# Gathers written out with fixed addresses, and one-hots made four chunks at a time, in a graph network's edge sums

## The diff under test

GpSimd's loop becomes straight code: one gather after the other, with a constant in its one wait, and the indices read from the list itself. ScalarE's index copies and their semaphore go. VectorE makes four one-hots in one instruction, behind the last add of each quad. The weighting of the one-head sum and of the router's sum becomes one instruction for four chunks; the four-head graph sum's stays in single chunks. TensorE waits once for a quad's one-hots, or for its weights.

```diff
-            freed = pool.alloc_register(f"freed{n}")
-            pool.reg_mov(freed, summed_at + 1 - RING)
-            with pool.Fori(0, turns) as i:
-                for u in range(RING):
-                    pool.wait_ge(c.indexed.sem, index_at + i * RING + (u + 1))
-                    pool.wait_ge(c.summed.sem, freed)
-                    pool.reg_add(freed, freed, 1)
-                    nc.gpsimd.indirect_dma_start(
-                        out=g[:, u, :], out_offset=None, in_=table,
-                        in_offset=bass.IndirectOffsetOnAxis(ap=idx[:, u:u + 1], axis=0)).then_inc(c.gathered[u], 16)
+            for k in range(chunks):
+                if k >= RING:
+                    pool.wait_ge(c.summed.sem, summed_at + k + 1 - RING)
+                nc.gpsimd.indirect_dma_start(
+                    out=g[:, k % RING, :], out_offset=None, in_=table,
+                    in_offset=bass.IndirectOffsetOnAxis(ap=slots.src[:, k:k + 1], axis=0)).then_inc(c.gathered[k % RING], 16)
...
-            def onehot(k, u):
-                nv.tensor_scalar(oh[:, u, :], c.iota[:, 0:P], slots.place[:, bass.ds(k, 1)], None,
+            def onehots(k, u):
+                nv.tensor_tensor(oh[:, u:u + QUAD, :], mid(c.iota[:, 0:P], QUAD), last(slots.place[:, bass.ds(k, QUAD)], P),
                                  ALU.is_equal).then_inc(c.onehots.sem, 1)
...
-                        renew(0)
                         v.wait()
...
                         for u in range(1, QUAD):
                             add_up(u)
-                            renew(u)
+                        renew()
...
-                                nv.tensor_scalar(oh[:, u, :], oh[:, u, :], e[:, q, u % QUAD, 0:1], None, ALU.mult).then_inc(c.weighted.sem, 1)
+                        elif heads > 1:
+                            gq = g[:, QUAD * q:QUAD * q + QUAD, :]
+                            gv = gq[:, :, 0:width].rearrange("p q (h c) -> p q h c", h=heads)
+                            pv = gq[:, :, width:width + heads].unsqueeze(3).broadcast_to([P, QUAD, heads, C])
+                            nv.tensor_tensor(gv, gv, pv, ALU.mult).then_inc(c.weighted.sem, 1)
+                        else:
+                            oq = oh[:, QUAD * q:QUAD * q + QUAD, :]
+                            nv.tensor_tensor(oq, oq, last(e[:, q, :, 0], P), ALU.mult).then_inc(c.weighted.sem, 1)
...
-                        act.wait_ge(c.gathered[u], gathered_at + i * 16 + 16)
-                        nc.scalar.copy(idx[:, u:u + 1], slots.src[:, bass.ds(i * RING + (u + RING), 1)]).then_inc(c.indexed.sem, 1)
```

More of the change, by code:

```diff
@@ L618, in gather_sum @@
     opening = QUAD if heads else 0
-    index_at, gathered_at, onehot_at = c.indexed.base, c.gather_base, c.onehots.base
+    gathered_at, onehot_at = c.gather_base, c.onehots.base
     summed_at, added_at, ready_at, weighted_at = c.summed.base + opening, c.added.base + opening, c.ready.base, c.weighted.base
@@ L623, in gather_sum @@
         nc.sbuf_tensor(f"g{n}", [P, RING, W], F32) as g, nc.sbuf_tensor(f"oh{n}", [P, RING, P], F32) as oh,
-        nc.sbuf_tensor(f"idx{n}", [P, RING], I32) as idx, nc.sbuf_tensor(f"ohT{n}", [P, 2, QUAD, P], F32) as oht,
+        nc.sbuf_tensor(f"ohT{n}", [P, 2, QUAD, P], F32) as oht,
         nc.sbuf_tensor(f"e{n}", [P, QUADS, QUAD, HEADS], F32) as e, nc.sbuf_tensor(f"e2{n}", [P, QUADS, QUAD, HEADS], F32) as e2,
@@ L679, in _ @@
                 side.vector_step(dve, 0, 0, j)
-            for u in range(RING - opening):
-                onehot(u, u)
+            for u in range(0, RING - opening, QUAD):
+                onehots(u, u)
             if heads:
@@ L696, in add_up, with renew @@
                         add(k0 + u, u, tiles[QUAD * q + u])
-                    def renew(u):
-                        onehot(k0 + (u + RING), (QUAD * q + u - opening) % RING)
+                    def renew():
+                        onehots(k0 + RING, (QUAD * q - opening) % RING)
                     if heads:
@@ L720, in _ @@
                             add_up(u)
-                            renew(u)
+                            if u == QUAD - 1:
+                                renew()
                             side_step(side and side.vector_step, dve, i, QUAD * q + u)
@@ L725, in _ @@
                         dve.wait_ge(c.expo.sem, expo_at + i * quads + (q + 1))
-                        for u in us[0:QUAD - 1] if spread_out else us:
-                            if heads > 1:
+                        if spread_out:
+                            for u in us[0:QUAD - 1]:
                                 gv = g[:, u, 0:width].rearrange("p (h c) -> p h c", h=heads)
                                 nv.tensor_tensor(gv, gv, last(g[:, u, width:width + heads], C), ALU.mult).then_inc(c.weighted.sem, 1)
-                            else:
-                                nv.tensor_scalar(oh[:, u, :], oh[:, u, :], e[:, q, u % QUAD, 0:1], None, ALU.mult).then_inc(c.weighted.sem, 1)
+                        elif heads > 1:
[6 more added lines that the diff above has]
+                            nv.tensor_tensor(oq, oq, last(e[:, q, :, 0], P), ALU.mult).then_inc(c.weighted.sem, 1)
                 v.leave()
@@ L751, in _ @@
                 side.scalar_step(act, 0, 0, j)
-            for u in range(RING):
-                nc.scalar.copy(idx[:, u:u + 1], slots.src[:, u:u + 1]).then_inc(c.indexed.sem, 1)
             if heads:
@@ L783, in turn @@
             def turn(i, q):
-                for u in range(QUAD * q, QUAD * q + QUAD):
-                    pe.wait_ge(c.onehots.sem, onehot_at + i * RING + (u + 1))
+                pe.wait_ge(c.onehots.sem, onehot_at + i * quads + (q + 1))
                 pe.wait_ge(c.feature_major.sem, flat_at + i * quads + (q - 1))
@@ L826, in _ @@
                         elif heads:
-                            pe.wait_ge(c.weighted.sem, weighted_at + i * RING + (u + 1))
+                            pe.wait_ge(c.weighted.sem, weighted_at + i * quads + (q + 1))
                         else:
-                            pe.wait_ge(c.onehots.sem, onehot_at + i * RING + (u + 1))
+                            pe.wait_ge(c.onehots.sem, onehot_at + i * quads + (q + 1))
                             pe.wait_ge(c.gathered[u], gathered_at + i * 16 + 16)
@@ L842, in gather_sum @@
     c.gather_base += 16 * turns
-    c.indexed.base += chunks + RING
-    c.onehots.base += chunks + RING - opening
+    c.onehots.base += quads * (turns + 1) - opening // QUAD
     c.summed.base += chunks + opening
@@ L852, in gather_sum @@
             c.scaled.base += quads * turns
-        c.weighted.base += quads * turns * (QUAD - 1) if spread_out else chunks
+        c.weighted.base += quads * turns * (QUAD - 1) if spread_out else quads * turns
         c.ready.base += quads * turns
@@ L1895, in __init__ @@
         self.taken = count("taken")
-        self.indexed = count("indexed")
         self.summed = count("summed")
```

## The program it belongs to

```python
# SAGE, twice (wx, then out1 as h)
msg = h[src]
agg = segment_sum(msg, dst, num_segments=n)
# attention, 4 heads of 64, then 1 head of 256; in the router 4 heads of 4
e = leaky_relu(es[src] + ed[dst], 0.2)
p = exp(e - m[dst])
alpha = p / z[dst]                 # z: the sum of p by dst
out = segment_sum(h[src] * alpha[:, :, None], dst, num_segments=n)
```

## The kernel as it stood

| | us |
|---|---|
| median of three runs (lowest, highest) | 3909.16 (3907.42, 3912.97) |
| the profiled execution's span | 3911.6 |
| the profiled execution's own time | one of such runs; not listed apart from the three above |
| first SAGE sum, 390 to 925 | in the rows below |
| second SAGE sum, 965 to 1500, 416 gathers | 535; TensorE busy 388.30, VectorE 295.54, GpSimd 395.88, granted clock 0.79 |
| four-head attention sum, 1850 to 2390 | in the rows below |
| one-head attention sum, 2500 to 3060, 416 gathers | 560; TensorE busy 444.33, VectorE 394.83, GpSimd 404.71, granted clock 0.83 |
| router's sum, 3166 to 3527 | in the rows below |

### Its profile

One profiled execution on the slowest core, in us unless ns is written; L12 is line 12 of the kernel. 1 busy time (PEld: TensorE's weight loads), 2 busy tenths in 40 slices (PEclk: granted clock), 3 DMA queues, 4 the chain that ended last, 5 costly groups with the idle time before them and its releaser, 6 DMA issues. The chain is left out here.

```text
span 3911.6 us, 78837 instructions
## 1 busy us (share of the span) xinstructions
PE 2957.1 (76%) x12353; PEld 2091.0 (53%) x12354; DVE 2534.9 (65%) x8807; ACT 1218.2 (31%) x4856; POOL 1878.1 (48%) x1962
## 2 busy tenths in 40 slices
PE   1990777776777776978788886588788488888999
PEld 0220443334333334446666665466666378887888
DVE  8997777776555555866777776677777644444332
ACT  1992444442111111112444443222222222222222
POOL 0000777772777771000777773177777247770000
PEclk9995999998887787989778887788888655558999
DMA  1001333333333332001333333133333300010000
GB/s 67 0 0 46 107 106 107 106 107 82 106 106 106 106 106 44 0 0 35 97 104 104 104 104 54 42 106 105 106 105 106 75 8 8 8 8 6 8 11 11
DMA packets 111674, 256.20 MB, mean 65 GB/s; under 512 B 36698, under 2 KB 55700, under 8 KB 110996
## 3 DMA queue, kind: packets, MB, share of 16 engines
q0 software_dynamic: 89088, 224.59, 22.8%
q1 hardware_dynamic: 22548, 31.20, 2.3%
HBM read 238.14 MB, written 17.52 MB: 65 GB/s over the span
## 5 line engine op out<-in xcount | busy, mean ns | idle before, releaser
L657 POOL DMA_INDIRECT g<-table_dram,idx x1664 | 1602.9, 963 | 1451.1 <-issue 637.3
L833 PE MATMUL sum<-g,oh 128*128 128x260 f32 (+1 forms) x3904 | 1350.6, 476 | 508.1 <-DMA g<-table_dram,idx 112.7
L833 PEld LDWEIGHTS sum<-g,oh 128*128 128x128 f32 x3904 | 819.3, 247 | 946.8 <-DVE acc L676 409.9
L676 DVE TENSOR_TENSOR acc<-acc,sum 128x260 f32 x1672 | 710.6, 425 | 428.4 <-PE sum L833 356.4
L667 DVE TENSOR_SCALAR oh<-iota,graph_place 128x128 f32<-128x128 f32 x1720 | 534.8, 314 | 10.6 <-PEq L1023 6.9
L798 PEld LDWEIGHTS look<-edm,ohT 128*128 128x128 f32 x2264 | 375.1, 241 | 87.0 <-issue 69.7
L798 PE MATMUL look<-edm,ohT 128*128 x2264 | 358.2, 285 | 49.7 <-issue 26.0
L777 ACT COPY idx<-graph_src 128x1 int32 x1664 | 246.2, 189 | 467.4 <-DMA g<-table_dram,idx 465.1
L657 POOL DMA_INDIRECT g<-router_dram,idx x288 | 272.9, 948 | 194.3 <-ACT idx L754 106.9
L707 DVE TENSOR_TENSOR e<-g,look 128x16 f32<-128x16 f32 (+1 forms) x280 | 46.9, 167 | 419.8 <-DMA g<-table_dram,idx 241.3
L748 ACT COPY ohT<-flip 128x512 f32<-128x512 f32 x286 | 166.7, 584 | 285.1 <-PE flip L789 284.9
(11 more groups left out here) (347 smaller groups left out, 3313.3 us busy)
## 6 DMA issues: line engine op xcount, KB each, us to landing
g<-table_dram,idx POOLq DMA_INDIRECT x1664, 2.8
table_dram<-table SPq DMA_DIRECT2D x52, 260.0 KB, 2.3
g<-router_dram,idx POOLq DMA_INDIRECT x288, 2.3
w<-in_w SPq DMA_DIRECT2D x2, 2048.0 KB, 9.6
x<-in_x SPq DMA_DIRECT2D x1, 3328.0 KB, 13.4
out_x<-x SPq DMA_DIRECT2D x13, 256.0 KB, 2.0
rows<-in_rows SPq DMA_DIRECT2D x1, 2124.0 KB, 17.1
sw<-in_sage SPq DMA_DIRECT2D x2, 512.0 KB
```

The lines of the kernel that those rows point to most:

```text
L657: nc.gpsimd.indirect_dma_start(out=g[:, u, :], out_offset=None, in_=table, in_offset=bass.IndirectOffsetOnAxis(ap=idx[:, u:u + 1], axis=0) ...
L676: nv.tensor_tensor(at, at, total[:, u, 0:W], ALU.add).then_inc(c.added.sem, 1)
L833: nc.tensor.matmul(total[:, u % 4, 0:W], oh[:, u, :], g[:, u, :], start=True, stop=True).then_inc(c.summed.sem, 1)
```

## Expected

GpSimd's gathers were taken to set the pace in all five sums; savings of 150 us (SAGE sums), 120 (four-head and one-head) and 30 (router's) made 300, to about 3609 us. Predicted: 3605 us, range 3535 to 3730.

## Timing with the edit

The edit cost 0.82% of the run time.

| | us |
|---|---|
| after, median of four runs (lowest, highest) | 3945.22 (3940.87, 3948.05) |
| before, beside it, median of four | 3910.59 (3907.42, 3912.97) |
| ratio, with its 95% interval | 1.0082 [1.007, 1.0094] |
| profiled execution after: its own time, its span | 3947.97, 3946.2 |

The change makes the kernel slower by 0.8%. VectorE and ScalarE were relieved and GpSimd was not, as the page of the kernel after shows (engine lines, slices, and groups with count, busy us, mean ns and idle time).

The account below looks back on a forecast made before the run.

Parts of the forecast that it names:

- GpSimd sets the pace in all five sums: All five edge sums: a gather every 1.25 us, 416 making 520 of the first stretch's 535 us, 288 making 360 of the router's 361.
- The 0.30 us between gathers are the engine's waits and register arithmetic: GpSimd, between gathers: one constant wait stays, the period falls from 1.25 to near 1.05 us, 0.20 saved per gather.
- the 0.08 to 0.12 us that it let remain: GpSimd, between gathers: estimated part of the 0.30 us gap left after the change, with one constant wait in it.
- The 300 us of gain: Five edge sums: 150 us in the two SAGE sums, 120 in the four-head and one-head sums, 30 in the router's.
- The price of four one-hots, 0.69 us: VectorE, each quad: one instruction of 0.69 us instead of 4 x 0.34, whole between a quad's last add and its weighting.
- The strongest way to the other side: Gap belongs to starting an indirect gather; larger VectorE instructions delay attention sums some 0.1 us a quad: about 3930 us; slower: 0.03.

## Review

### Why the prediction was wrong

The main cause of the outcome: GpSimd sets the pace before and after at 1.25 us a gather, the change did not shorten that, and its four-chunk VectorE instructions hold up the gathers that begin under them. Gathers lasted 35.4 us more in all, and the execution 34.6 us more: with the gathers written out and VectorE left as it was, the kernel took 3911.18 us against 3917.11 of the kernel before.

- **GpSimd sets the pace in all five sums: right.** VectorE lost 139 us of busy time and ScalarE 233, and nothing was gained by it; the 35.4 us more in the gathers came out as 34.6 us in the span.
- **The 0.30 us between gathers are the engine's waits and register arithmetic, and 0.18 to 0.22 of it go: the step that failed.** The gap held no data wait, and from that the prediction concluded that it held work that could be taken away; no row showed the 0.08 to 0.12 us that it let remain. The register work and all but one wait were taken away, and 0.30 us stayed, also in the first 16 gathers of a sum, which have no wait: 1.25 us a gather and not 1.05, nothing saved and not 0.20. With each gather split into two of 64 rows, 0.30 us also passed between the halves, and the kernel took 6212.55 us. The trace of before held the answer already: in 691 of its gaps no wait and no register work ran, in 1,256 some did, and both last 0.303 to 0.306 us. So the gap belongs to each gather as GpSimd runs it. The 300 us of gain were all hung on this step. The gathers written out alone changed the time by a ratio of 0.9985 [0.9975, 0.9995].
- **The price of four one-hots, 0.69 us: right** (685 ns measured). Its place in the sum was not: the prediction looked for its cost in VectorE's and TensorE's order of work, and never asked what GpSimd does meanwhile.
- **The strongest way to the other side, that the 0.30 us stay while the larger instructions delay the attention sums by 0.1 us a quad, 3930 us: the first half came true, the second by another road.** It got a chance of a few in a hundred. The one-head sum lost 22.4 us over 104 quads, 0.22 us a quad, in its gathers; the four-head sum, where the weighting stayed as it was, lost 2.4 and the two SAGE sums, which that rival left out, 4.0 and 5.3.

The delay is a wait of GpSimd for VectorE. In the one-head sum gathers that began 0.17 and 0.05 us into a four-chunk weighting ended 0.82 and 0.81 us after its end. The adds, with one operand in PSUM, held none up: of the 267 gathers that began under an add of the graph sums, none took over 0.96 us. With the one-hot's row of counts moved to PSUM in the second SAGE sum alone, the instruction stayed as long (683 ns), and that sum's gathers went from 527.6 to 520.2 us. With the one-head weighting put back into four instructions of one tensor and one scalar, the ratio was 1.0045 [1.0028, 1.0061] and not 1.0082, and the one-head sum's gathers went from 553.5 to 537.2 us.

The Trainium skill states this rule. In "SBUF — State Buffer", section "Who interferes with whom", a VectorE instruction with two SBUF inputs contends with a GpSimd instruction that reads SBUF, as these gathers read their indices. The Trainium skill's section "Summary: rules for kernel authors" in "SBUF — State Buffer" adds that the one that issues second is fully blocked until the first finishes. The traces agree in the main: under a one-hot with two SBUF operands a gather took 1.33 us, under one with an operand in PSUM 0.95. In two things the measurement differs, and decides: a gather that waits ends 0.82 us after VectorE and not its whole 0.95, so its first 0.13 us are not blocked, and a gather that starts up to 0.03 us behind VectorE still goes first.

Signs of it stood in the trace of before: in the four-head sum, gathers that began under the weighting (256 elements, two SBUF operands) lasted up to 1.22 us, and that sum's gathers span 534.6 us where the first SAGE sum's span 520.6. The plainest one opens the one-head sum, a gather that began under a VectorE instruction of 6,656 elements with both operands in SBUF and took 7.70 us:

```profile
2531.50 7.09 DVE L1006 TENSOR_TENSOR acc<-table,self 128x6656 f32<-128x6656 f32 x1 [0.32 <-ACT self L1015]
2531.72 7.70 POOL L657 DMA_INDIRECT g<-table_dram,idx  x1 [0.30 <-issue]
```

What stays open: what GpSimd does in the 0.30 us. Two register operations and two waits for each gather passed unseen in the kernel before; more of them was not tried. Nor was a kernel in which no four-chunk instruction had two SBUF operands.

### What to carry to other kernels

A constant gap between an engine's instructions, with no releaser that was late, need not be the code that stands there: look first for a place where that code is absent, such as the first turns of a ring, or a gap in which the trace has none of it, and see whether the gap is there too. Where GpSimd's gathers set the pace, fewer and larger ones are the thing to try (64 rows cost 0.90 us and 128 rows 0.95, and 0.30 come with each; more than 128 rows was not tried). Do not lengthen VectorE instructions with two SBUF operands beside them: an operand in PSUM took a one-hot of 512 elements out of the gathers' way, and instructions of 128 elements with one tensor and a scalar stood in it for little. A long one with one tensor and a scalar was not tried.

### What the runs showed of the hardware

- A gather of 64 rows takes 0.90 us, one of 128 rows 0.95, and 0.30 us pass before the next in every run. Half the rows take only 0.04 to 0.05 us off the 1.25; the router's rows of 20 elements cost the same 0.94 to 0.95 us as the graph's rows of 260.
- Who is first counts, to within 0.03 us. A gather that began 0.03 us after the four-chunk weighting took 0.94 us, and VectorE's instruction took 0.75 instead of 0.69, so VectorE waited; one that began 0.05 us after took 1.45.
- A gather that waits ends some 0.82 us after the VectorE instruction, whatever that one's length: it took 1.45 us under one of 0.69 and 7.70 us under one of 7.09.
- Short instructions of one tensor and a scalar, which is also read from SBUF, hold gathers up too, but little, and these gathers as well end 0.82 us after them: in the one-head sum with all of VectorE's work in single chunks, 62 gathers that began under one took over 0.03 us more than 0.945, 4.0 us together, 0.06 us each; with the four-chunk instructions it was 87 gathers and 27.4 us, 0.32 us each.
